# MLP weights transposed on VectorE in 32 by 32 blocks instead of on TensorE

### What is the reference?

```python
# attention: x is [1, 1024, 256], 16 heads, causal; softmax and W_o, then
x = x + layernorm(attention(layernorm(x)))
# MLP with 4-bit codes and one scale for each block of 32 along the last axis
Wg = dequant(gate_W_packed, gate_scales)   # [2048, 256], codes int32 [2048, 128], scales [2048, 8]
Wu = dequant(up_W_packed, up_scales)       # [2048, 256], the same
Wd = dequant(down_W_packed, down_scales)   # [256, 2048], codes int32 [256, 1024], scales [256, 64]
inter = gelu_tanh(x @ Wg.T) * (x @ Wu.T)
x = x + layernorm(inter @ Wd.T)
```

### Which lines change?

The codes are loaded with the rows of a chunk permuted, so that its 32 by 32 blocks lie where the transposed blocks have to be; one VectorE transpose of 128 by 1024 f32 (it turns each 32 by 32 block by itself) replaces the eight TensorE transposes. The high part (ScalarE) and the low part are then made from SBUF, 1024 columns at a time, and the low part moves from VectorE to GpSimd. The scales are loaded in the same order; those of gate and up are put into their places by 16 small matmuls and a copy. A chunk's code load becomes four DMAs, with runs of 128 B for gate and up. The step tables of nearly all side jobs are new; the projections of the last groups stand at steps 106 to 127 (103 to 127 before).

```diff
-        WJOB_STEPS = [49, 54, 58, 59, 108, 111, 115, 117, 146, 147, 147, 156, 156, 158, 159, 159,
-            163, 164, 167, 170, 171, 173, 175, 178]
+        FLIP_STEPS = [47, 64, 104, 111, 143, 148, 152, 157, 163, 167, 173, 178]
...
+        TURNED = [DQ[:, 1, :].rearrange("p (t k b) -> p t k b", t=16, k=2),
+                  DQ[:, 1, :].rearrange("p (j t b) -> p j t b", j=2, t=16)]
+        def flipped(q, part):
+            m, c = CHUNKS[q]
+            if m < 2:
+                w = (WG, WU)[m][part].rearrange("p k (t i b) -> p t k i b", t=NT, i=4)
+                return w[:, :, :, c, :]
+            return WD[part][:, :, 64 * c:64 * c + 64].rearrange("p t (j b) -> p j t b", j=2)
... # load_codes: one DMA before, four now
-                    sp.dma_start(CODES[a].rearrange("p (n w) -> p n w", n=4),
-                                 (gw, uw)[m][:, 4 * c:4 * c + 4, :]).then_inc(ld_raw[a], 16)
+                for i in range(4):
+                    r = RAW[32 * i:32 * i + 32, a, :]
+                    if m < 2:
+                        w = (gate_w, up_w)[m][512 * c:512 * c + 512, 32 * i:32 * i + 32]
+                        sp.dma_start(r.rearrange("p (t w) -> p t w", w=32),
+                                     w.rearrange("(t b) w -> b t w", b=32)).then_inc(ld_raw[a], 16)
... # GpSimd, dequant: one buffer DQ[:, 0] where there were two, so it waits for the turn before
-                if q >= 2:
-                    pool.wait_ge(s_wax, 2 * (q - 1))
+                else:
+                    pool.wait_ge(s_flip, q)
... # GpSimd, new
+            def flip_low(q):
+                pool.wait_ge(s_whl, q + 1)
+                nc.gpsimd.tensor_tensor(flipped(q, 1), TURNED[q // 8], flipped(q, 0), ALU.subtract)\
+                    .then_inc(s_wll, 1)
... # ScalarE, flip_high for whi
+                act.wait_ge(s_flip, q + 1)
+                nc.scalar.activation(flipped(q, 0), TURNED[q // 8], ACT.Copy).then_inc(s_whl, 1)
... # TensorE
-                for a in range(4):
-                    mm = nc.tensor.transpose(PS[:, aux_bank("weights", j), 128 * a:128 * a + 128],
-                                             src, ident[:, :])
+            def scale_turn():
+                for c in range(4):
+                    for i in range(4):
+                        mm = nc.tensor.matmul(o[32 * i:32 * i + 32, c, :, :],
+                                              ident[:, 32 * c:32 * c + 32],
+                                              s[:, :, :, 2 * i:2 * i + 2], start=True, stop=True,
+                                              tile_position=(0, 32 * i), skip_group_check=True)
... # VectorE: flip for wlo
-                    V_.tensor_tensor(w[1][:, k, cols], src, w[0][:, k, cols], ALU.subtract)\
-                        .then_inc(s_wfr, 1)
+            def flip(q):
+                dve.wait_ge(s_deq, q + 1)
+                if q:
+                    dve.wait_ge(s_wll, q)
+                V_.transpose(out=DQ[:, 1, :], in_=DQ[:, 0, :]).then_inc(s_flip, 1)
```

More of the change, by code:

```diff
@@ L195, in layer_kernel @@
         s_nl = sem("s_nl")
-        s_wax = sem("s_wax")
+        s_gp = sem("s_gp")
+        s_gx = sem("s_gx")
+        s_flip = sem("s_flip")
         s_whl = sem("s_whl")
-        s_wfr = sem("s_wfr")
+        s_wll = sem("s_wll")
         s_rot = sem("s_rot")
@@ L279, in layer_kernel @@
         LOAD_STEP = 10
[L280 to L284, removed]
[7 rows of a table removed]
[L292 to L297, removed]
-        WJOB_STEPS = [49, 54, 58, 59, 108, 111, 115, 117, 146, 147, 147, 156, 156, 158, 159, 159,
-            163, 164, 167, 170, 171, 173, 175, 178]
+        JOB_STEPS = [0, 0, 0, 0, 0, 0, 0, 0, 0, 0, 0, 0, 11, 12, 15, 19, 20, 21, 23, 25, 27, 28, 33,
+            38, 59, 61, 62, 63, 67, 67, 68, 71, 72, 73, 74, 76, 106, 106, 107, 108, 111, 115, 116,
+            116, 119, 120, 123, 127]
+        QHI_STEPS = [0, 0, 0, 0, 21, 26, 31, 39, 67, 71, 76, 79, 115, 119, 126, 127]
+        UNIT_STEPS = [0, 0, 0, 0, 0, 0, 0, 0, 0, 0, 0, 0, 0, 0, 1, 1, 2, 2, 3, 3, 3, 3, 3, 3, 4, 5,
[7 rows of a table added]
+        SHIFT_STEPS = [0, 14, 44, 60, 94, 108, 132, 156]
+        VALUE_STEPS = [0, 0]
+        SPLIT_STEPS = [0, 0, 0, 3, 4, 4]
+        SCALE_STEPS = [13, 23, 24, 31]
+        SPREAD_STEPS = [37, 51, 86, 90, 131, 136, 144, 149, 156, 159, 167, 169]
+        DEQUANT_STEPS = [40, 53, 92, 107, 134, 140, 145, 152, 158, 161, 168, 173]
+        FLIP_STEPS = [47, 64, 104, 111, 143, 148, 152, 157, 163, 167, 173, 178]
         assert len(JOB_STEPS) == 6 * GROUPS and len(UNIT_STEPS) == len(UNITS)
@@ L305, in layer_kernel @@
         CHUNKS = [(m, c) for m in range(2) for c in range(4)] + [(2, c) for c in range(4)]
-        WJOBS = [(m, c, k) for m, c in CHUNKS for k in range(2)]
         EARLY = [("R", 2), ("S", 2), ("N", 2)]
@@ L335, in layer_kernel @@
             AUX += [("unit", u) for u in at(UNIT_STEPS, t, UNITS_UPTO[0])]
-            AUX += [("weights", j) for j in at(WJOB_STEPS, t)]
             AUX += [("shift", n) for n in at(SHIFT_STEPS, t, 1)]
@@ L339, in layer_kernel @@
                 AUX += [("scale", 0)]
+            if t == SCALE_STEPS[3]:
+                AUX += [("turn", 0)]
         AUX_BANK = [5 + i % 3 if i < TURNS else 7 for i in range(len(AUX))]
@@ L428, in _ @@
             sp.dma_start(WO[:, :, :], w_o.rearrange("(k p) e -> p k e", p=128)).then_inc(ld_wo, 16)
[L429 to L437, removed]
+            for i in range(4):
+                r = slice(32 * i, 32 * i + 32)
+                for m, s in enumerate((gate_s, up_s)):
+                    sp.dma_start(SG[r, m, :].rearrange("p (t b) -> p t b", b=8),
+                                 s[512 * i:512 * i + 512, :].rearrange("(t a) b -> a t b", a=32))\
+                        .then_inc(ld_s, 16)
+                sp.dma_start(SG[r, 2, :].rearrange("p (j t) -> p j t", j=8),
+                             down_s[:, 16 * i:16 * i + 16].rearrange("(j b) t -> b j t", b=32))\
+                    .then_inc(ld_s, 16)
             def load_codes(q):
@@ L444, in load_codes @@
                     sp.wait_ge(s_deq, q - 1)
-                if m < 2:
-                    sp.dma_start(CODES[a].rearrange("p (n w) -> p n w", n=4),
-                                 (gw, uw)[m][:, 4 * c:4 * c + 4, :]).then_inc(ld_raw[a], 16)
-                else:
-                    sp.dma_start(CODES[a], dw[:, c // 2, 512 * (c % 2):512 * (c % 2 + 1)])\
-                        .then_inc(ld_raw[a], 16)
+                for i in range(4):
[5 more added lines that the diff above has]
+                    else:
+                        w = down_w[64 * c:64 * c + 64, 256 * i:256 * i + 256]
+                        sp.dma_start(r.rearrange("p (j w) -> p j w", w=256),
+                                     w.rearrange("(j b) w -> b j w", b=32)).then_inc(ld_raw[a], 16)
             def rope_rows(buf, hf, part, done):
@@ L552, in _ @@
                         rope_rows(1, hf, BOTH, ld_kr[3])
-                for j in at(WJOB_STEPS, t):
-                    if j % 2 and j // 2 + 2 < len(CHUNKS):
-                        load_codes(j // 2 + 2)
+                for q in at(DEQUANT_STEPS, t):
+                    if q + 2 < len(CHUNKS):
+                        load_codes(q + 2)
             ov = out.rearrange("o (b p) e -> p (o b) e", p=128)
@@ L630, in dequant @@
                 if q == 0:
-                    pool.wait_ge(s_sf, 1)
-                if q >= 2:
-                    pool.wait_ge(s_wax, 2 * (q - 1))
+                    pool.wait_ge(s_gx, 1)
+                else:
+                    pool.wait_ge(s_flip, q)
                 codes = CODES[q % 2].bitcast(F16).rearrange("p (b k) -> p b k", k=QB)
[L635 to L639, removed]
+                sc = SG[:, m, 32 * c:32 * c + 32]
+                nc.gpsimd.tensor_tensor(DQ[:, 0, :].rearrange("p (b k) -> p b k", k=QB), codes,
                                         sc.unsqueeze(2).broadcast_to([128, 32, QB]),
                                         ALU.mult).then_inc(s_deq, 1)
+            def flip_low(q):
+                pool.wait_ge(s_whl, q + 1)
+                nc.gpsimd.tensor_tensor(flipped(q, 1), TURNED[q // 8], flipped(q, 0), ALU.subtract)\
+                    .then_inc(s_wll, 1)
             for m in range(2):
@@ L708, in _ @@
                     dequant(q)
+                for q in at(FLIP_STEPS, t):
+                    flip_low(q)
                 if t >= STEP0:
@@ L838, in query_hi, with flip_high @@
                     .then_inc(s_qhi, 1)
[L840 to L844, removed]
+            def flip_high(q):
+                act.wait_ge(s_flip, q + 1)
+                if q == 4:
                     act.wait_ge(s_sc, 2 * (LAST[GROUPS - 3] + 1))
-                if j == 16:
+                if q == 8:
                     act.wait_ge(s_aux, len(JOB_ORDER))
@@ L946, in _ @@
                         split_weights(i)
-                    for j in at(WJOB_STEPS, t):
-                        whi(j)
```

(50 more changed lines are left out.)

### What did one profiled run look like?

How to read it: one execution, slowest core, us unless ns; L and a number is a source line. 1 busy time by engine, 2 the same in 40 slices (tenths; PEclk the granted TensorE clock), 3 DMA queues, 4 the chain that set the end, 5 groups by cost and what they waited for, 6 DMA issues and landing times.

```text
span 442.0 us, 7477 instructions
## 1 busy us (share of the span) xinstructions
PE 408.0 (92%) x2691; PEld 209.4 (47%) x2691; DVE 300.6 (68%) x590; ACT 227.2 (51%) x349; POOL 174.6 (40%) x211
## 2 busy tenths in 40 slices
PE   0998789999999999999999979999999999999992
PEld 0542234334454344454344445554666666556661
DVE  4588499628993269854499978565677755676654
ACT  2662374574447654558545356555534455544451
POOL 2352154345332645145444451452333433244433
PEclk9999699999999999999999989999999999999998
DMA  9956563435102562026630010000000000000001
GB/s 213 234 90 142 125 151 65 114 88 136 42 12 50 138 158 51 1 50 171 142 89 30 25 49 24 2 0 1 2 0 2 0 2 0 1 12 25 12 1 47
DMA packets 37235, 27.61 MB, mean 62 GB/s; under 512 B 16208, under 2 KB 31312, under 8 KB 37200
## 3 DMA queue, kind: packets, MB, share of 16 engines
q1 hardware_dynamic: 32240, 25.57, 24.2%
q10 hardware_dynamic: 4960, 1.57, 1.8%
HBM read 8.26 MB, written 1.05 MB: 21 GB/s over the span
## 4 chain that ended last, share of the span: by engine, by line
PE 68%; DVE 22%; ACT 5%; issue 3%; ACTq 1%; POOL 1%; DVEq 0%
PE PS L994 14%; PE PS L998 13%; PE PS L996 13%; DVE MXB L1530 10%; PE PS L1347 9%; PE PS L1210 5%; PE PS L1141 4%; PE PS L1175 2%; PE PS L1092 2%; DVE RAW L1599 2%; DVE BITS L1603 1%; ACT PT L865 1%; PE PS L1257 1%; PE PS L1017 1%; DVE RAW L1608 1%
## 5 line engine op out<-in xcount | busy, mean ns | idle before, releaser
L865 ACT ACTIVATE PT<-PS,nrm 128x1024 f32<-128x1024 f32 (+3 forms) x96 | 86.0, 899 | 70.6 <-PE PS L998 70.1
L1530 DVE TENSOR_REDUCE MXB<-PS 128x1 f32<-128x512 f32 (+3 forms) x152 | 90.8, 655 | 15.0 <-PE PS L1147 11.7
L716 POOL TENSOR_TENSOR QQ<-PT,QQ 128x512 f16<-128x512 f32 x32 | 37.0, 1157 | 84.8 <-ACT QQ L974 84.8
L994 PE MATMUL PS<-QQ,KK 128*128 128x512 f16 (+3 forms) x192 | 63.2, 331 | 1.8 <-issue 1.8
L996 PE MATMUL PS<-QQ,KK 128*128 128x512 f16 (+3 forms) x192 | 62.5, 328 | 0.0
L998 PE MATMUL PS<-QQ,KK 128*128 128x512 f16 (+3 forms) x192 | 62.5, 328 | 0.0
L670 POOL TENSOR_SCALAR_AFFINE_SELECT PT<-PT 128x256 f32<-128x256 f32 x64 | 28.3, 445 | 72.3 <-ACT PT L865 71.9
L1141 PE MATMUL PS<-KK,QQ 128*128 128x512 f16 (+3 forms) x192 | 50.7, 328 | 5.3 <-DVE MXB L1530 2.7
L960 ACT ACTIVATE PT<-PS,SM 128x512 f32<-128x512 f32 x32 | 22.0, 687 | 58.7 <-PE PS L998 58.7
L1347 PE MATMUL PS<-WP,QQ 128*128 128x256 f16 x384 | 47.2, 273 | 0.7 <-ACT QQ L974 0.5
L1347 PEld LDWEIGHTS PS<-WP,QQ 128*128 128x128 f16 x384 | 37.4, 98 | 12.0 <-ACT QQ L974 0.8
(11 more groups left out here) (198 smaller groups left out, 762.4 us busy)
## 6 DMA issues: line engine op xcount, KB each, us to landing
KK<-KST SPq DMA_DIRECT2D x28, 128.0 KB, 2.4
STG<-STG SPq DMA_DIRECT2D x48, 64.0 KB, 2.0
QQ<-QN SPq DMA_DIRECT2D x24, 128.0 KB, 2.3
QQ<-WP SPq DMA_DIRECT2D x24, 128.0 KB, 2.3
KK<-KR SPq DMA_DIRECT2D x8, 256.0 KB, 4.5
X<-in_L_attn_x_dram SPq DMA_DIRECT2D x2, 512.0 KB, 5.5
QQ<-QN SPq DMA_DIRECT2D x16, 64.0 KB, 2.0
QQ<-WP SPq DMA_DIRECT2D x16, 64.0 KB, 2.0
```

The costliest lines, as they stand in the source:

```text
L716: nc.gpsimd.tensor_tensor(IH[:, k % 3, 1, :], itr[:, k % 2, :], IH[:, k % 3, 0, :], ALU.subtract).then_inc(m_lo, 1)
L865: nc.scalar.activation(PT[:, k % 2, 2 * p:2 * p + 2, 0:w], PS[:, 2 * p:2 * p + 2, 0:w], ACT.Exp, scale=ESC).then_inc(s_ex, 1)
L994: nc.tensor.matmul(out_, lhs[0], rhs[0], start=start, stop=False, skip_group_check=not check)
L1530: V_.tensor_reduce(MXB[:, n % 2, part, s, h0:h0 + nh], bank(aux_bank("unit", u), nh * (k1 - k0)).rearrange("p (h t) -> p h t", h=nh), AX.X ...
```

### What were the times without the change?

| what | value |
|---|---|
| time, median of 3 (lowest to highest) | 444.24 us (444.04 to 444.28) |
| profiled execution: time, span | 443.76 us, 442.0 us |
| TensorE matmul busy | 408.0 us (92%) |
| VectorE busy | 300.6 us (68%) |
| ScalarE busy | 227.2 us (51%) |
| GpSimd busy | 174.6 us (40%) |
| chain that ended last, by engine | PE 68%, DVE 22%, ACT 5%, issue 3% |
| of it PE L1092, the transposes of weights | 2% |

### Did it help?

Run time went up by 2.0%.

The changed kernel takes 452.0 us (451.17 to 453.33, 4 runs), the kernel before 444.25 us beside it: ratio 1.0205, 95% interval 1.016 to 1.0251. It is slower by about 8 us, where 434 us were forecast.

A forecast was written before the change was run, and what follows sets the result against it. The prediction took TensorE to bound the attention loop: 444.2 us, less 16.5 for transposes and waits, plus 1 for small matmuls and 5.5 for exponentials and late cuts, gives about 434 us, range 428 to 442.

The forecast's parts named there:

- TensorE bounds the loop: Attention loop, 165 to 285 us: TensorE busy 114.1 of 120 us; removing transposes (12.7 us) and waits (3.8 us) saves 16.5 us.
- TensorE meets the exponentials more often: Attention loop: without transposes filling the gap, a third of 48 quads wait 0.2 to 0.4 us, 3 to 6 us lost.
- Sixteen small matmuls: Added once on TensorE for the scales of gate and up: about 1 us, estimated from a transpose's 0.13 us.
- VectorE's load stays: VectorE loses 24 subtractions, 16.5 us, and gains 12 turns of 1.1 to 1.4 us each, 13 to 17 us.
- GpSimd has the room: GpSimd gains 12 subtractions of 1024 columns, about 28 us, and can take them, in one queue with the causal cuts.
- The strongest way to slower: Single-buffer ring over three engines delays maxima and cuts, 1 us per 12 chunks, plus 3 us later start: 449 us; slower 0.14.
- Late causal cuts: Attention loop: cuts queue on GpSimd behind the added subtractions, and the product with V waits, perhaps 1 us.
- The clock: Attention loop, 165 to 285 us: granted clock given as 0.99, with no cost for a lower clock in the sum.
- The DMA's smaller runs: Start of the kernel: smaller DMA runs delay it by 3 us, counted only in the slower case of 449 us.
- neither theory: Follow-up theories: long GpSimd operations stop VectorE's SBUF operations; or the ring of waits and GpSimd's queue before the cuts cost time.

### Why was the prediction wrong?

The changed kernel took 452.0 us (444.25 before, 434 forecast). The main cause: GpSimd's 1024-column operations (dequantization, 1.9 us, and the low part, 2.1 us, which the change gave it) stop most kinds of VectorE operations between SBUF tensors until they end. In the changed order this happened 12 times in the attention loop (3 before), 9 of them between 240 and 285 us; the row maxima behind them on VectorE come late, and TensorE waits. With both operations replaced by stand-ins, four operations on one column each that together last as long or longer (53.2 us in all for 50.1), all waits kept, the changed kernel took 442.0 us, not 452.0; with the low part alone replaced, 446.4 us. The time by which VectorE's repeated instructions outlasted their shortest form was 5.3 us before, 21.9 us after, and 2.4 us with both replaced. And the gain that was to outweigh such a cost was small: while GpSimd's queue kept its length, TensorE's relief was worth a fifth of its length or less, as the first point shows.

Point by point:

- *TensorE bounds the loop, so 16.5 us of transposes and waits come off nearly whole.* This step failed. The 12.7 us for the transposes themselves were right. But with three of four transposes left out of the kernel before, 8.3 us of TensorE's work, it took 441.9 us, a ratio of 0.9960 to the kernel before at 443.6: 1.8 us gained, a fifth. (The waits ahead of the transposes, 3.8 us, stayed in that run, at 5.3 us.) The changed kernel with the stand-ins, 442.0 us beside 443.6, was no faster than the kernel before with its own long dequantization replaced alike, 440.7 us beside 442.4. A busy share of 95% over 120 us (114.1 of 120) hid that from 240 to 270 us, where 40 of the 96 transposes stand, TensorE was busy 25.8 of 30 us and VectorE 25.3, and most of TensorE's waits there ended at VectorE. The forecast kept two thirds of the relief (16.5 less 5.5 given back).
- *TensorE meets the exponentials more often, 3 to 6 us given back.* About right as a size in the changed kernel, not in the count: TensorE waited 5.4 us for them in 9 places, where it had waited 1.1 us before (a third of the 48 key blocks was forecast). With the stand-ins it was 6.9 us.
- *Sixteen small matmuls, 1 us.* They held TensorE for 0.5 us.
- *VectorE's load stays.* This step failed too, and it carries the main cause. The terms named were right (a turn takes 1.235 us, estimated 1.1 to 1.4), but an instruction that the change does not touch was taken to keep its length. Seven such groups (bit operations, the steps behind the maxima) grew from 36.6 to 53.5 us. VectorE's busy time rose by 17.9 us, and it was busy 29.0 of 30 us from 240 to 270 us.
- *GpSimd has the room.* It had: 28.6 us more busy time, 28 forecast, at 45% of the span. The failure is that room on GpSimd is not free for VectorE. The rows to see it were in the profile before: VectorE's bit operation with a median of 428 ns took 2020 ns at 254.3 us, beside a dequantization that ran from 253.9 to 256.1 us (start, length, instruction):

```profile
254.33 2.02 DVE L1603 TENSOR_SCALAR BITS<-RAW 128x512 int32<-128x512 int32 x1
253.89 2.17 POOL L639 TENSOR_TENSOR DQ<-RAW,SG 128x1024 f32<-128x1024 f16 x1 [0.69 <-PE PS L1092]
```

The page SBUF — State Buffer of the Trainium skill, section "Who interferes with whom", says that VectorE in a two-port mode, or with two SBUF inputs while GpSimd reads SBUF, contends with GpSimd for a shared pair of ports, that the one that starts first holds it for the whole instruction, and that the other blocks; a reduction never contends on this chip. The trace agrees: tensor_scalar of 128x512 went from 0.43 to 2.2 us, while 152 reductions from PSUM stayed at 693 ns or less.

- *The strongest way to slower was the ring of dequantization, turn, high and low part, 449 us.* Its time is 3 us from the measured one, in part by luck: it named the right operations and engines and the late maxima, but waits alone are the smaller part. With stand-ins of one quarter length, so that ring and queue are short too, the kernel took 438.1 us, against 442.0 with stand-ins of full length; by the ratios to the runs of before beside each, 0.9%, about 4 us. The stops are worth 2.3%, about 10 us. Even with the stops gone and the ring short the kernel was 1.2% faster than the one before, 5 us, where 10 were forecast.
- *Late causal cuts, which the product with V waits for, perhaps 1 us.* In the changed kernel no matmul waited for a cut; TensorE's waits ended at VectorE and the exponentials. With the stand-ins in place, two waits for cuts came to 2.6 us.
- *The clock.* It was taken as 0.99 throughout. After the change it is 0.77 from 240 to 270 us, where TensorE was busy 21.1 of 30 us: 23.9 us of the loop at 1.2 GHz, 10.2 before. Matmuls in these 13.7 us more take twice as long (the instruction behind a maximum's matmul of 512 columns starts after 0.22 us at the upper level and after 0.43 us at the lower, both medians), so up to 6.8 us of the loss is the clock's. That it answered to the idle time is not shown: with the low part alone replaced, TensorE sat idle as long (24.1 us) and the lower level held for 13.7 us.
- *The DMA's smaller runs, 3 us of later start.* Not seen: the first quad's shift matmuls start at 45.3 us (44.9 before).

The sum, from the traces: transposes gone -12.7 us, sixteen small matmuls +0.5, idle time +12.9 (24.2 less 11.3), lower clock up to +6.8, together +7.5, with 8.8 measured in the profiled executions; the rest is idle time outside this stretch or in shorter gaps (over the whole span it grew by 14.2 us). Open remain the shares of the new step tables (some gaps, such as 1.49 us ahead of a row-maximum job at 101.3 us, are in neither theory) and of the four-part code loads; neither was run alone. A second buffer for dequantization was not tried either.

### What carries over to other kernels?

Before work goes to GpSimd because it is idle, list VectorE's instructions between SBUF tensors that will run beside it, and price each meeting at the rest of GpSimd's instruction; operations with an operand in PSUM were not held up here. Read the worth of a relieved engine in a window the size of the stage, and ask in it which engine ended the waits: a share of 95% over 120 us had a place of 86% in it where the relief was to act. Look at the granted clock where TensorE gets idle time: here the time at its lower level rose from 10.2 to 23.9 us along with it.

### What did the runs show of the hardware?

- A VectorE tensor_scalar of 128x512 int32 in SBUF takes 0.43 us alone and 1.2 to 2.2 us if it starts inside a GpSimd operation of 1.9 to 2.4 us; it ends up to 0.3 us after that. Even a scalar_tensor_tensor of 128x16 took 1.86 us (L1557), 0.23 us at its shortest.
- VectorE's statistics operation for the layer norm, which reads one SBUF tensor (128x256 f32, L1637), was not held up: 0.42 us when it started inside GpSimd operations with 0.8 and 2.05 us left.
- A VectorE 32 by 32 turn of 128x1024 f32 takes 1.23 to 1.25 us in all 12 cases. Five met short GpSimd operations (0.4 to 0.9 us) and one also the start of one of 1.2 us; none started inside a long one, so whether a turn would be held up there is not shown.
- The same subtraction was not held up from PSUM (0.68 to 0.69 us for 512 columns, in four cases started inside a dequantization) and was from SBUF (1.2 us at best and up to 2.3 for 1024): turning on VectorE moved the operand from one to the other.
- One-column GpSimd operations of 0.54 us, 96 of them, left VectorE's stops at 2.4 us, with GpSimd as busy as in the changed kernel (203.7 and 203.2 us): GpSimd's busy time by itself does not stop VectorE. Whether it is the length of the single operation or the columns that it touches was not separated.
